# Fusion attention of a three-stage kernel: single-pass projections, the mask added by VectorE, and a new order of a batch's steps

## The chip, the cores and the metric

The kernel runs on one core of a Trainium2 chip. The metric is device time in microseconds (us) of one execution. The kernel before has a median of 4062.45 us over three runs (4056.39 to 4069.39).

## What is computed

Images (8, 3, 112, 112) become 49 patch tokens each, and 512 text tokens go through a four-layer encoder. Both are joined to 561 tokens of 192 channels for each of 8 batches. Then comes the fusion attention, the stage that the change is about, and then a mixture of 8 experts with the best 2 of each token. The attention, cut to its core:

```
h = concatenate([image_tokens, text_tokens], axis=1)          # (8, 561, 192)
x = layernorm(h)
q, k, v = split_heads(x @ W_qkv.T)                            # 12 heads of 64
dots = q @ k.T * scale[head]
dots = where(eye(561), -987654321.0, dots)                    # no token attends to itself
out  = softmax(dots) @ v
h = h + out @ W_out.T + b_out
h = h + experts(layernorm(h))                                 # top 2 of 8
```

## The kernel before

Everything is fp32 outside, and products that need fp32 accuracy are made in one of two ways. A plain fp32 matmul is one instruction that TensorE (PE) runs in several passes; the profile records it as two matmuls. A single-pass product takes float32r operands: a value is split into a rounded part `hi` and a remainder `lo`, and the products hi·hi, hi·lo and lo·hi are summed in PSUM. The scores already use this: `q_hl`, `k_hh`, `q_hm` and `k_l1` hold the parts of q and k, so a tile of scores is two products (L1360) for each of two column ranges, 256 and 306 wide. The projections of q, k and v (L1334, L1342) and the product of probabilities and values (L1378) are plain fp32.

The 561 tokens of a batch are five tiles of rows, four of 128 and one of 49. Steps of a batch, one letter each in the order string `A_ORDER` (L984):

- q: the token transposes `t` (two halves of 96 channels, L1326) and the projections `qk` of a pair of heads (L1334). ScalarE (ACT) copies the rounded part out (L1439, L1441), VectorE (DVE) the remainder (L1675, L1678), and three DMAs of the SyncE queue (SP) per pair place the copies that the two products need (L1184 to L1188).
- v: the projection of the values of one row tile (L1342), copied out by DVE (L1690).
- m and s: `max`, a 128x561 tile of scores of one head on PE with the mask added by a small bf16 matmul of `eye16` and `mask16` (L1363), then DVE's maximum of each row (L1695); `sum`, ACT's exponential in place with that maximum as its bias and the row sums as a second output (L1417).
- s also holds `lse`, the logarithm for four heads (L1423); x: `maxt`, which transposes the resulting shift (L1368), splits it and sends it by two DMAs into a row of `q_hm` (L1200).
- e: `exp`, the transposed scores with the shift in the product, and ACT's exponential into `probs` (L1453). GpSimd (POOL) zeroes the diagonal (L1264).
- p: `pv`, probabilities times values of a pair of heads (L1378), and `take`, DVE's copy of the result (L1666).
- w: the output projection (L1386). l: the layer norm. r: the routing of the batch before to experts, DVE for most of it (L1510 the gate's products).

A batch has 60 max tiles and 60 exp tiles, 12 qk jobs, 5 v jobs, 30 pv jobs. All PE jobs but pv write one of three PSUM buffers `a_ring`, used in turn; a job waits until the job three before it on the ring was read out (`Region.freed`). Every engine takes its part of the steps in the order of the string, so an engine that waits for one step holds all later ones back. The first group of four heads of the next batch is projected and its maxima are taken within the batch (`next_batch`). The program is a run-ahead (A_AHEAD), a first and a second batch, five looped batches, a last batch and a close; after it the experts' phase (`m_` names) begins.

At the start of the attention SP loads the weights (L1226), DVE sets `k_l1` to ones (L1714), POOL sets `q_hm` to zeros (L1298) and then prepares the routing (`set_route`, L1280 to L1292).

## Time and profile before

| | |
|---|---|
| median of three runs | 4062.45 us |
| profiled execution: time, span | 4068.51 us, 4066.6 us |
| encoder, to the attention's first instruction | 2244.9 us |
| PE's first matmul of the attention | 2261.7 us |
| PE's first qk job of the first batch, behind the run-ahead | 2298.4 us |
| landing of a 64 KB DMA of the encoder, median from its issue | 2.4 us |
| PE's last matmul of a probability and value product | 3606.1 us |
| share of busy time over the span | PE 91%, DVE 58%, ACT 52%, POOL 27% |

Times of rows are from the span's start. A matmul's row begins when its data begins to stream and ends, by a model, some 0.15 us after the next one may start; how long a job holds PE is therefore read from start to start of neighbouring rows. The idle time behind the bar of a group is what its engine waited just before it.

### The profile page before, as it was taken

To read this page: it belongs to the slowest core of one execution; us is meant where nothing else is said; L and a number is where in the kernel's file an instruction comes from. 1 tells how busy PE (TensorE), PEld (TensorE's weight loads), DVE (VectorE), ACT (ScalarE), POOL (GpSimd) and SP (SyncE) were. 2 spreads that over 40 slices of the span, in tenths; PEclk is the share of its full clock that TensorE was granted. 3 is DMA by queue.
4 is the path that set the end of the run, shared out by engine and by line. 5 is a ranking of instruction groups with operands and counts; after the bars stand their busy time and mean duration, and the time that the engine had idled before them with its cause. 6 is when DMAs were issued, how large, how long until landed. Compare 5 with 4: busy or idle time off the path is not lost. (4 is left out here: it accounts for less than half of the span.)

```text
span 4066.6 us, 56569 instructions
## 1 busy us (share of the span) xinstructions
PE 3693.4 (91%) x21744; PEld 2475.2 (61%) x21744; DVE 2374.0 (58%) x4486; ACT 2123.8 (52%) x3282; POOL 1112.7 (27%) x1035
## 2 busy tenths in 40 slices
PE   4899999999999999999996699999999999958998
PEld 3355555555555555555554477767666676637998
DVE  6566666666666566666652555565655656644444
ACT  0555555454545555555543475665756657523333
POOL 5132333232323333332322101102121021123444
PEclk7899999999999999999998899999999999988999
DMA  7242333333232323233317211111111111105663
GB/s 180 85 130 78 113 98 104 96 95 114 88 121 80 116 92 115 81 111 103 98 56 230 66 33 33 32 37 32 33 42 35 37 34 32 38 23 177 171 175 97
DMA packets 238732, 356.66 MB, mean 88 GB/s; under 512 B 43280, under 2 KB 137264, under 8 KB 234272
## 3 DMA queue, kind: packets, MB, share of 16 engines
q1 hardware_dynamic: 214464, 288.91, 24.4%
q0 software_dynamic: 23232, 63.36, 5.8%
q8 instruction: 173, 2.83, 0.3%
q10 hardware_dynamic: 768, 0.79, 0.1%
q14 instruction: 95, 0.78, 0.1%
HBM read 230.37 MB, written 107.36 MB: 83 GB/s over the span
## 5 line engine op out<-in xcount | busy, mean ns | idle before, releaser
L640 DVE TENSOR_REDUCE mx<-ring 128x2 f32<-128x1024 f32 x768 | 920.5, 1222 | 466.2 <-PE ring L405 459.9
L533 ACT ACTIVATE probs<-ring 128x1024 f32<-128x1024 f32 x768 | 767.0, 1024 | 438.2 <-PE ring L418 431.7
L1695 DVE TENSOR_REDUCE a_nmx<-a_ring 128x1 f32<-128x561 f32 (+1 forms) x480 | 343.6, 736 | 196.3 <-PE a_ring L1360 101.1
L1417 ACT ACTIVATE a_ring<-a_ring,a_nmx 128x561 f32<-128x561 f32 (+1 forms) x480 | 333.8, 695 | 220.3 <-DVE a_nmx L1695 218.5
L405 PE MATMUL ring<-k_stack,q_stack 48*128 48x512 f32 x1536 | 369.8, 486 | 73.5 <-DVE mx L640 40.9
L418 PE MATMUL ring<-q_stack,k_stack 64*128 64x512 f32 x1536 | 355.4, 480 | 53.4 <-DVE mx L640 39.4
L1264 POOL TENSOR_SCALAR_AFFINE_SELECT a_probs<-a_probs 128x256 f32<-128x256 f32 (+1 forms) x240 | 93.3, 389 | 1105.9 <-ACT a_probs L1453 1105.7
L432 PE MATMUL acc<-probs,vals 128*32 128x512 f32 x3072 | 377.2, 609 | 0.7 <-ACT probs L533 0.7
L1453 ACT ACTIVATE a_probs<-a_ring 128x561 f32<-128x561 f32 (+1 forms) x480 | 286.5, 636 | 170.7 <-PE a_ring L1360 168.9
L1360 PE MATMUL a_ring<-a_k_hh,a_q_hl 128*128 128x256 f32 (+1 forms) x960 | 311.6, 340 | 22.8 <-DVE a_q_hl L1675 11.3
L405 PEld LDWEIGHTS ring<-k_stack,q_stack 48*128 48x128 f32 x1536 | 147.7, 193 | 291.8 <-DVE mx L640 99.7
L418 PEld LDWEIGHTS ring<-q_stack,k_stack 64*128 64x128 f32 x1536 | 143.3, 190 | 275.6 <-issue 84.5
L1360 PE MATMUL a_ring<-a_q_hl,a_k_hh 128*128 128x256 f32 (+1 forms) x960 | 289.6, 327 | 18.6 <-ACT a_ring L1417 12.7
L478 PE MATMUL ring<-w,relu 128*128 128x192 f32 x1536 | 279.8, 333 | 1.4 <-ACT relu L540 1.4
L1378 PE MATMUL a_acc<-a_probs,a_vals 128*64 128x305 f32 (+1 forms) x1920 | 274.6, 411 | 6.0 <-POOL a_probs L1264 6.0
L1360 PE MATMUL a_ring<-a_k_l,a_q_hm 128*128 128x256 f32 (+1 forms) x960 | 271.5, 291 | 0.0
L478 PEld LDWEIGHTS ring<-w,relu 128*128 128x128 f32 x1536 | 246.4, 190 | 33.5 <-issue 31.1
L1360 PE MATMUL a_ring<-a_q_hm,a_k_l 128*128 128x256 f32 (+1 forms) x960 | 264.1, 292 | 0.0
L48 POOL TENSOR_SCALAR var_eps<-mv 128x4 f32<-128x4 f32 (+1 forms) x65 | 14.8, 228 | 841.4 <-DVE mv L575 841.3
L1360 PEld LDWEIGHTS a_ring<-a_q_hl,a_k_hh 128*128 128x128 f32 (+1 forms) x960 | 168.5, 176 | 100.9 <-ACT a_ring L1417 33.9
L1882 ACT ACTIVATE m_hid<-m_ring,m_table 128x384 f32<-128x384 f32 x186 | 107.6, 579 | 226.9 <-PE m_ring L1861 226.9
L1360 PEld LDWEIGHTS a_ring<-a_k_hh,a_q_hl 128*128 128x128 f32 (+1 forms) x960 | 171.7, 179 | 70.5 <-ACT a_ring L1417 18.1
(231 smaller groups left out, 6961.1 us busy)
## 6 DMA issues: line engine op xcount, KB each, us to landing
q_stack<-qk_scratch SPq DMA_DIRECT2D x576, 64.0 KB, 2.4
k_stack<-qk_scratch SPq DMA_DIRECT2D x576, 64.0 KB, 2.5
qk_scratch<-qk_hi SPq DMA_DIRECT2D x32, 768.0 KB, 3.6
qk_scratch<-qk_lo SPq DMA_DIRECT2D x32, 768.0 KB, 5.2
a_q_hm<-a_q_hl SPq DMA_DIRECT2D x48, 280.5 KB
a_k_hh<-a_k_hh SPq DMA_DIRECT2D x48, 280.5 KB
tokens<-h_out SPq DMA_DIRECT2D x33, 384.0 KB, 2.6
h_in<-tokens SPq DMA_DIRECT2D x32, 384.0 KB, 4.1
```

The lines of the kernel that those rows point to most:

```text
L405: last = nc.tensor.matmul(buf[:, r, :], q_st[s][terms, t, P * i:P * i + P], k_st[s][terms, t, :], start=True, stop=True)
L418: last = nc.tensor.matmul(buf[:, r, :], k_st[s][terms, t, P * kt:P * kt + P], q_st[s][terms, t, :], start=True, stop=True)
L432: last = nc.tensor.matmul(acc[g % 2][32 * hh:32 * hh + 32, :], vals[s][:, kt, 4 * (n // 2) + hh, :], probs[n % 2][:, hh, j, :], start=(n % ...
L478: last = nc.tensor.matmul(buf[:, i // 2, D * (i % 2):D * (i % 2) + D], relu[:, k2, P * i:P * i + P], w2[:, k2, :], start=(k2 == 0), stop=( ...
L533: nc.scalar.activation(probs[n % 2][:, pair:pair + 2, x // 2, :], buf[:, :, :], ACT.Exp, scale=DK ** -0.5).then_inc(act, 1)
L640: nc.vector.tensor_reduce(mx[s][:, i, :].rearrange("p (r t) -> p r t", r=2)[:, :, t], buf[:, :, :], AX, ALU.max).then_inc(dve, 1)
L1360: last = nc.tensor.matmul(flat(buf)[0:r, n0:n0 + w], a, b[:, n0:n0 + w], start=(m == 0), stop=(m == 1 and not masked))
L1378: last = nc.tensor.matmul(flat(acc)[DH * r:DH * r + DH, n0:n0 + w], vals[:, i, 2 * p + r, :], probs[i][:, r, n0:n0 + w], start=(i == 0), s ...
L1417: nc.scalar.activation(buf, buf, ACT.Exp, bias=nmx[0:r, i, h:h + 1], accum_out=sums[0:r, i, h:h + 1]).then_inc(act, 1)
L1453: nc.scalar.activation(probs[i][0:r, h % 2, :], flat(buf)[0:r, 0:N], ACT.Exp).then_inc(act, 1)
L1695: nc.vector.tensor_reduce(nmx[0:r, i, h:h + 1], flat(buf)[0:r, 0:N], AX, ALU.max, negate=True).then_inc(dve, 1)
L1882: nc.scalar.activation(hid[n % 2][:, m, :], ring[R.buffer[now]][:, 0:BLOCK], ACT.Gelu, bias=table[n % TABLES][:, BUP + m:BUP + m + 1]).the ...
```

## The change

**Projections.** `wqk` and `wv` are split once into `hi` and `lo` parts, and the transposed tokens into `x_hi` (by ACT, in place of `xT`) and `x_lo` (a new DVE subtraction, for each of the two `t` jobs). The 192 channels are packed as 128 rows and 64 rows, the remainder of the 64 sitting in rows 64 to 128, so that five single-pass products make each column range of q, k and v instead of two fp32 products.

**Mask.** The bf16 matmul is gone. DVE's maximum becomes `tensor_tensor_reduce`: it reads the scores and a slice of a bf16 tile `masks` (zeros with the scaled identity in the middle), writes the negated masked scores back to PSUM, and gives the minimum of them, the negated maximum, as a second output. ACT's `sum` then uses scale -1.

**Storage.** q and k of six pairs of heads lie in five slots in turn (`slot_of`), the shift lies in spare rows of `q_hm`, and so each `maxt` sends four DMAs instead of two. The second product of the scores takes 66 rows instead of 128. Scratch of the routing and the raw weights lie in `oT`; `take` of pairs 4 and 5 waits for the routing step `own2`.

**Order.** `A_ORDER` is another string.

**Start and end.** SP loads the projection weights in 12 pieces; ACT and DVE split the first four heads' part, POOL the rest (`split_far`); POOL sets the rows of `k_l1` and `q_hm`. The comparison `mine` moves from the close of the attention to the start of the experts' phase.

```diff
-A_ORDER = "qqvweevewemsqvmvsmmsmssqevmwsmeswreereemmsmpsmsmsmsrspermmsrspreemrserqmprmsrpesrpmrsmsrqeerlsrpperqprxemresrmsprqpremsreerelermsmrqprmsermprsmsrsmrpsqrmersmprseeremremsrspremsmepseremrmpsrsqrmemrssmrsqrseprperqxqreprmmsrsmrspereemrsmrspereerpepremrmsmrsprsmsrmmsrmsreesrmsrmmsrpmrssermprseeremrepprsemrsmrseerserpeprperxpprprr"
+A_ORDER = "qqvqqvwmeswmmsswmswmrsvqvvmermsmsrrsprreeeeeeemesmrrpsemmrsmpsmsprsmresmmmsrrspspeerermemlsprssqqqpxrrpeemresmmrrpsseerleeeememsspeperremrsmsmrpmrrsspreeerermmrmsspemsrsmqrsqrpremesrmrmmsmprsrsmrrrspsrqqsprrqqxppeeeemsmmsprrmsmssmprserepreermrmsmrrpsmrsprseeeerrrreeeememrprssreemmsmsprrrsrperreeepemmssmpsmmpsrrrrpprrpsrsrpxrr"
+SLOTS = 5
+
+def slot_of(batch, pair):
+
+    return (PAIRS * batch + pair) % SLOTS
...
-                        for k, rows in enumerate((shift_hi, shift_lo)):
-                            sp.dma_start(q_hm[DH + k:DH + k + 1, GH * g:GH * g + GH, 0:N].bitcast(F32),
-                                         rows.bitcast(F32)).then_inc(max_in[g], 16)
+                        for p in (2 * g, 2 * g + 1):
+                            first = 2 * slot_of(it + R.turn0 + next_batch(R, 2 * p), p)
+                            own = slice(2 * (p % 2), 2 * (p % 2) + 2)
+                            for k in range(2):
+                                sp.dma_start(q_hm[DH + k:DH + k + 1, first:first + 2, 0:N].bitcast(F32),
+                                             q_hm[KC + own.start:KC + own.stop, k, 0:N].bitcast(F32)).then_inc(max_in[g], 16)
...
+            def split_far():
+
+                g.wait_ge(far_in, 16 * 8)
+                nc.gpsimd.tensor_copy(part_of(wqk_hi)[:, :, :, NEAR:H2 * DH], raw_qk[:, :, :, NEAR:H2 * DH]).then_inc(far_set, 1)
+                nc.gpsimd.tensor_copy(wv_hi[:, :, :], raw_v).then_inc(far_set, 1)
...
-                        for n0, n in COLS:
-                            for c in range(2):
-                                last = nc.tensor.matmul(flat(buf)[:, n0:n0 + n], wqk[:, c, P * j:P * j + P],
-                                                        xT[:, c, n0:n0 + n], start=(c == 0), stop=(c == 1))
+                        for n0, n in COLS_E:
+                            x = slice(n0, n0 + n)
+                            for m, (w, v) in enumerate(((wqk_hi[:, 0, f], x_hi[:, 0, x]), (wqk_hi[:, 0, f], x_lo[:, x]),
+                                                        (wqk_lo[:, 0, f], x_hi[:, 0, x]), (wqk_hi[:, 1, f], x_hi[:, 1, x]),
+                                                        (wqk_lo[:, 1, f], x_hi[:, 1, x]))):
+                                last = nc.tensor.matmul(flat(buf)[:, n0:n0 + n], w, v, start=(m == 0), stop=(m == 4))
...
-                            if masked:
-                                last = nc.tensor.matmul(flat(buf)[0:r, P * i:P * i + r], eye16[0:r, 0:r],
-                                                        mask16[0:r, 0:r], start=False, stop=True)
...
-                        nc.scalar.activation(buf, buf, ACT.Exp, bias=nmx[0:r, i, h:h + 1],
+                        nc.scalar.activation(buf, buf, ACT.Exp, scale=-1.0, bias=nmx[0:r, i, h:h + 1],
...
+                    if kind == "t":
+                        c, rows = step[1], (P, D - P)[step[1]]
+                        v.wait_ge(act, R.done(it, "act", step, now + 1))
+                        low = x_lo[:, 0:N] if c == 0 else x_hi[D - P:P, 1, 0:N]
+                        nc.vector.tensor_tensor(low, flat(buf)[0:rows, 0:N], x_hi[0:rows, c, 0:N].bitcast(F32),
+                                                ALU.subtract).then_inc(dve, 1)
+                        continue
...
-                        nc.vector.tensor_reduce(nmx[0:r, i, h:h + 1], flat(buf)[0:r, 0:N], AX, ALU.max,
-                                                negate=True).then_inc(dve, 1)
+                        own = flat(buf)[0:r, 0:N]
+                        nc.vector.tensor_tensor_reduce(own, own, masks[0:r, 4 * P - P * i:4 * P - P * i + N], -1.0, LARGEST,
+                                                       ALU.add, ALU.min, nmx[0:r, i, h:h + 1]).then_inc(dve, 1)
...
-            nc.vector.memset(k_l1[:, :, :].bitcast(F32), 1.0).then_inc(ready, 1)
```

The v projection (L1342 before) gets the same five products over 384 columns.

The order of instructions shows three places. The first is ACT, in a looped batch from the second logarithm (heads 8 to 11) on. `a_probs` is written by `exp`, `a_ring,a_sums` by `sum`, `a_q_hl` and `a_k_hh` by a qk job, `a_xT` 4x561 (now `a_q_hm` 4x561) by `maxt`. Before:

```order
L1423 ACT_TABLE_LOAD
L1423 ACTIVATE a_logs<-a_sums 128x20
L1453 ACT_TABLE_LOAD
L1453 ACTIVATE a_probs<-a_ring 128x561
L1439 ACTIVATE a_q_hl<-a_ring,a_scales 64x561 x2
L1447 ACTIVATE a_xT<-a_ring 4x561
L1453 ACTIVATE a_probs<-a_ring 49x561 x2
L1417 ACTIVATE a_ring,a_sums<-a_ring,a_nmx 128x561 x2
L1441 ACTIVATE a_k_hh<-a_ring 64x561 x2
L1453 ACTIVATE a_probs<-a_ring 128x561
L1417 ACTIVATE a_ring,a_sums<-a_ring,a_nmx 128x561
```

The same place in the change:

```order
L1476 ACT_TABLE_LOAD
L1476 ACTIVATE a_logs<-a_sums 128x20
L1494 ACTIVATE a_q_hl<-a_ring,a_scales 64x561 x2
L1496 ACTIVATE a_k_hh<-a_ring 64x561 x2
L1502 ACTIVATE a_q_hm<-a_ring 4x561
L1508 ACT_TABLE_LOAD
L1508 ACTIVATE a_probs<-a_ring 128x561 x2
L1508 ACTIVATE a_probs<-a_ring 49x561 x2
L1470 ACTIVATE a_ring,a_sums<-a_ring,a_nmx 128x561 x4
L1470 ACTIVATE a_ring,a_sums<-a_ring,a_nmx 49x561
L1470 ACTIVATE a_ring,a_sums<-a_ring,a_nmx 128x561
L1508 ACTIVATE a_probs<-a_ring 128x561 x4
```

The qk and maxt copies now stand between the two table loads, and exponentials and sums come in longer runs. On PE the same batch has 28 runs of single exp jobs, 20 of single max jobs before, and 12 and 20 after; the other runs have two to eight jobs.

The second place is PE, a qk job (pair 1 of the next batch). Before, with the job before it:

```order
L1334 MATMUL a_ring<-a_xT,a_wqk 128x256 x2
L1334 MATMUL a_ring<-a_xT,a_wqk 128x305 x2
L1368 MATMUL a_ring<-a_ident,a_shift 4x128 x4
L1368 MATMUL a_ring<-a_ident,a_shift 4x49
L1334 MATMUL a_ring<-a_xT,a_wqk 128x256 x2
L1334 MATMUL a_ring<-a_xT,a_wqk 128x305 x2
```

The change:

```order
L1388 MATMUL a_ring<-a_x_hi,a_wqk_hi 128x256
L1388 MATMUL a_ring<-a_x_lo,a_wqk_hi 128x256
L1388 MATMUL a_ring<-a_x_hi,a_wqk_lo 128x256
L1388 MATMUL a_ring<-a_x_hi,a_wqk_hi 128x256
L1388 MATMUL a_ring<-a_x_hi,a_wqk_lo 128x256
L1388 MATMUL a_ring<-a_x_hi,a_wqk_hi 128x306
L1388 MATMUL a_ring<-a_x_lo,a_wqk_hi 128x306
L1388 MATMUL a_ring<-a_x_hi,a_wqk_lo 128x306
L1388 MATMUL a_ring<-a_x_hi,a_wqk_hi 128x306
L1388 MATMUL a_ring<-a_x_hi,a_wqk_lo 128x306
```

Four fp32 products, eight passes' records in the profile, become ten single-pass ones.

The third place is DVE in the run-ahead, from the first layer norm's end on. Before:

```order
L1478 TENSOR_SCALAR a_tok<-a_tok,a_mv,a_rstd 49x192
L1675 SCALAR_TENSOR_TENSOR a_q_hl<-a_ring,a_scales,a_q_hl 64x561 x2
L1678 TENSOR_TENSOR a_k_l<-a_ring,a_k_hh 64x561 x2
L1675 SCALAR_TENSOR_TENSOR a_q_hl<-a_ring,a_scales,a_q_hl 64x561 x2
L1678 TENSOR_TENSOR a_k_l<-a_ring,a_k_hh 64x561 x2
L1695 TENSOR_REDUCE a_nmx<-a_ring 128x1 x4
L1695 TENSOR_REDUCE a_nmx<-a_ring 49x1
```

The change, where ISA is the reduction and the second ISA row the read of its accumulator:

```order
L1535 TENSOR_SCALAR a_tok<-a_tok,a_mv,a_rstd 49x192
L1735 TENSOR_TENSOR a_x_lo<-a_ring,a_x_hi 128x561
L1735 TENSOR_TENSOR a_x_hi<-a_ring,a_x_hi 64x561
L1744 SCALAR_TENSOR_TENSOR a_q_hl<-a_ring,a_scales,a_q_hl 64x561 x2
L1747 TENSOR_TENSOR a_k_l<-a_ring,a_k_hh 64x561 x2
L1744 SCALAR_TENSOR_TENSOR a_q_hl<-a_ring,a_scales,a_q_hl 64x561 x2
L1747 TENSOR_TENSOR a_k_l<-a_ring,a_k_hh 64x561 x2
L1765 ISA a_ring,a_nmx<-a_ring,a_masks 128x561
L1765 ISA a_nmx 128x1
```

Each maximum is two instructions of DVE now, and two subtractions stand between the layer norm and the first qk job.

## Rows read from the trace of the kernel before

**Rows 1.** Windows: one looped batch. Window, length, busy us (instructions) by engine, clock, DMA, GB/s.

```profile
2709.10:2876.80 167.70, 161.62 (x1007) 116.81 (x1006) 99.25 (x265) 108.66 (x219) 27.02 (x46) 1.00 0.15 36
```

**Rows 2.** Timeline of PE: token transposes of two batches in turn. Start, length, instruction.

```profile
2709.14 0.82 PE L1326 MATMUL a_ring<-a_ident,a_tok 128*96 128x128 f32 x5
...
2876.77 0.82 PE L1326 MATMUL a_ring<-a_ident,a_tok 128*96 128x128 f32 x5
```

**Rows 3.** Timeline of PE: masked max jobs, then a pv job and the next max.

```profile
2760.52 0.28 PE L1360 MATMUL a_ring<-a_k_hh,a_q_hl 128*128 128x256 f32 x1
...
2760.76 0.23 PE L1363 MATMUL a_ring<-mask,eye 128*128 128x128 bf16 x1
2760.80 0.38 PE L1360 MATMUL a_ring<-a_k_hh,a_q_hl 128*128 128x306 f32 x1
2761.02 0.30 PE L1360 MATMUL a_ring<-a_k_l,a_q_hm 128*128 128x306 f32 x1
2761.16 0.28 PE L1360 MATMUL a_ring<-a_k_hh,a_q_hl 128*128 128x256 f32 x1
...
2762.48 1.17 PE L1378 MATMUL a_acc<-a_probs,a_vals 128*64 128x256 f32 x8
2763.58 0.38 PE L1360 MATMUL a_ring<-a_k_hh,a_q_hl 128*128 128x256 f32 x1
2763.80 0.28 PE L1360 MATMUL a_ring<-a_k_l,a_q_hm 128*128 128x256 f32 x1
```

**Rows 4.** Timeline of PE: one exp job and the start of the next.

```profile
2775.35 0.28 PE L1360 MATMUL a_ring<-a_q_hl,a_k_hh 128*128 128x256 f32 x1
...
2775.58 0.30 PE L1360 MATMUL a_ring<-a_q_hl,a_k_hh 128*128 128x306 f32 x1
...
2775.86 0.28 PE L1360 MATMUL a_ring<-a_q_hl,a_k_hh 128*128 128x256 f32 x1
```

**Rows 5.** Timeline of PE: a v job, a qk job and the maxt behind it.

```profile
2808.89 2.74 PE L1342 MATMUL a_ring<-a_wv,a_xT 96*128 96x384 f32 x8
...
2910.65 2.06 PE L1334 MATMUL a_ring<-a_xT,a_wqk 96*128 96x256 f32 x8
2912.54 0.73 PE L1368 MATMUL a_ring<-a_ident,a_shift 128*4 128x128 f32 x5
```

**Rows 6.** Timeline of PE in the experts' phase: single-pass products, 384 columns, five records apart.

```profile
3905.51 0.33 PE L1861 MATMUL m_ring<-m_x_hi,m_wup_lo 128*128 128x384 f32 x1
...
3906.38 0.34 PE L1861 MATMUL m_ring<-m_x_hi,m_wup_lo 128*128 128x384 f32 x1
```

**Rows 7.** Groups by line, the looped batch of Rows 1: xcount | busy, mean ns | idle before.

```profile
L1695 DVE TENSOR_REDUCE a_nmx<-a_ring 128x1 f32<-128x561 f32 (+1 forms) x61 | 43.7, 736 | 23.6 <-PE a_ring L1360 12.4 <-PE a_ring L1363 10.8
L1678 DVE TENSOR_TENSOR a_k_l<-a_ring,a_k_hh 64x561 fp32r<-64x561 f32 x12 | 8.9, 740 | 7.7 <-ACT a_k_hh L1441 7.6
L1675 DVE SCALAR_TENSOR_TENSOR a_q_hl<-a_ring,a_scales,a_q_hl 64x561 fp32r<-64x561 f32 x12 | 9.6, 802 | 9.9 <-ACT a_q_hl L1439 9.8
L1510 DVE SCALAR_TENSOR_TENSOR r_prod<-r_xw,r_gate 128x192 f32<-128x192 f32 x40 | 12.4, 355 | 0.1
L1510 DVE DVE_READ_ACCUMULATOR r_prod<-r_xw,r_gate 128x1 f32 x40 | 3.1, 78 | 0.0
L1417 ACT ACTIVATE a_ring<-a_ring,a_nmx 128x561 f32<-128x561 f32 (+1 forms) x60 | 41.7, 695 | 28.3 <-DVE a_nmx L1695 28.1
L1386 PE MATMUL a_ring<-a_wo,a_oT 128*128 128x192 f32 (+1 forms) x60 | 10.5, 327 | 0.0
```

**Rows 8.** Timeline of the attention's start, and a placing DMA of SP in a batch.

```profile
2249.06 5.68 DVE L1714 MEMSET a_k_l<- 128x6744 f32 x1 [1.35 <-issue]
2261.71 2.57 PE L1326 MATMUL a_ring<-a_ident,a_tok 128*96 128x128 f32 x10 [29.36 <-DVE a_tok L1478]
2261.72 2.77 POOL L1287 COPY r_gate<-a_vals 128x1536 f32<-128x1536 f32 x1 [1.42 <-DMA r_numbers<-in_numbers]
...
2902.57 0.65 SPq L1184 DMA_DIRECT2D a_q_hm<-a_q_hl  x1
```

More of the change, by code:

```diff
@@ L1052, in added @@
         return int(kind in {"mm": Attention.on_pe + ("pv",), "act": ("t", "sum", "lse", "maxt", "exp"),
-                            "dve": ("qk", "v", "max", "lse", "maxt", "take", "wo", "count")}[name])
+                            "dve": ("t", "qk", "v", "max", "lse", "maxt", "take", "wo", "count")}[name])
 def flat(buf):
@@ L1180, in place @@
             def place(R, it, c, p, now):
-                heads = slice(2 * p, 2 * p + 2)
+                first = 2 * slot_of(it + R.turn0 + next_batch(R, 2 * p), p)
+                heads = slice(first, first + 2)
                 if c == "q":
@@ L1324, in steps @@
                         pe.wait_ge(ln, per_batch(R, it, 15, BASE + 30))
+                        first, rows = ((0, P), (P, D - P))[c]
                         for i, r in TILES:
-                            last = nc.tensor.transpose(flat(buf)[0:KC, P * i:P * i + r], tok[0:r, i, KC * c:KC * c + KC],
+                            last = nc.tensor.transpose(flat(buf)[0:rows, P * i:P * i + r], tok[0:r, i, first:first + rows],
                                                        ident[0:r, 0:r])
@@ L1340, in steps @@
                             w = H2 * DH // 2
-                            for c in range(2):
-                                last = nc.tensor.matmul(buf[0:r, half, 0:w], xT[:, c, P * i:P * i + r],
-                                                        wv[:, c, half * w:half * w + w], start=(c == 0), stop=(c == 1))
+                            f, x = slice(half * w, half * w + w), slice(P * i, P * i + r)
+                            for m, (a, b) in enumerate(((x_hi[:, 0, x], wv_hi[:, 0, f]), (x_hi[:, 0, x], wv_lo[:, 0, f]),
+                                                        (x_lo[:, x], wv_hi[:, 0, f]), (x_hi[:, 1, x], wv_hi[:, 1, f]),
+                                                        (x_hi[:, 1, x], wv_lo[:, 1, f]))):
+                                last = nc.tensor.matmul(buf[0:r, half, 0:w], a, b, start=(m == 0), stop=(m == 4))
                     elif kind in ("max", "exp"):
@@ L1433, in steps @@
                     if kind == "t":
-                        nc.scalar.activation(xT[:, step[1], :], flat(buf)[0:KC, 0:N], ACT.Copy).then_inc(act, 1)
+                        c, rows = step[1], (P, D - P)[step[1]]
+                        nc.scalar.activation(x_hi[0:rows, c, 0:N], flat(buf)[0:rows, 0:N], ACT.Copy).then_inc(act, 1)
                     elif kind == "qk":
@@ L1455, in _ @@
             sc.sem_inc(act, BASE)
-            sc.wait_ge(fixed_in, 48)
-            sc.wait_ge(ready, 4)
+            sc.wait_ge(near_in, 64)
+            nc.scalar.activation(part_of(wqk_hi)[:, :, :, 0:NEAR], raw_qk[:, :, :, 0:NEAR], ACT.Copy).then_inc(near_hi, 1)
+            sc.wait_ge(fixed_in, 32)
+            sc.wait_ge(ready, 2)
             for R in (R_AHEAD, R_FIRST, R_SECOND):
@@ L1657, in steps @@
                         (moments, normalise)[step[1]](R, it)
+                        if R is R_AHEAD and step[1] == 0:
+                            v.wait_ge(near_hi, 1)
+                            nc.vector.tensor_tensor(part_of(wqk_lo)[:, :, :, 0:NEAR], raw_qk[:, :, :, 0:NEAR],
+                                                    part_of(wqk_hi)[:, :, :, 0:NEAR].bitcast(F32), ALU.subtract).then_inc(near_lo, 1)
                     elif kind == "lse":
@@ L1665, in steps @@
                         await_step(v, R, it, "mm", ("pv", p, 4), now)
+                        if p >= 4:
+                            await_step(v, R, it, "route", ("r", "own2"), now)
                         nc.vector.tensor_copy(oT[:, p, :], flat(acc)[:, 0:N]).then_inc(dve, 1)
-                    if kind not in ("qk", "v", "max", "maxt", "wo", "count"):
+                    if kind not in ("t", "qk", "v", "max", "maxt", "wo", "count"):
                         continue
                     buf = ring[R.buffer[now]]
+                    if kind == "t":
+                        c, rows = step[1], (P, D - P)[step[1]]
+                        v.wait_ge(act, R.done(it, "act", step, now + 1))
[3 more added lines that the diff above has]
+                        continue
                     if kind == "qk":
@@ L1807, in _ @@
             sp.dma_start(ident[:, :], dram["ident"]).then_inc(fixed_in, 16)
+            sp.dma_start(experts[:, :], dram["numbers"][0:EXPERTS].partition_broadcast(P)).then_inc(experts_in, 16)
             for n in range(NBLOCKS):
```

152 lines of the change are left out of this document (97 added, 55 removed).

## The prediction, made before the change was run

> **What bounds the kernel now.** I read the page first: PE is busy for 91% of the span, no other engine for over 58%, and the change touches the attention alone, some 1345 us from PE's first matmul at 2261.7 to its last product of values at 3606.1. Then the windows of one looped batch [rows 1]: the batch lasts 167.6 us, by the token transposes of two batches in turn [rows 2], with PE busy for 161.6 of it, ACT for 109, DVE for 99, at the full clock. So PE sets the pace, and the question is how much of its 161.6 is work.
>
> The timeline answers that, job by job, read from the start of a job to the start of the next. A masked max takes 0.64 (2760.52 to 2761.16) [rows 3], an exp, which has the same four products without a mask, 0.51 [rows 4], a pv job 1.10 [rows 3], a qk job 1.89, a v job 2.58, as eight records of 2.74 less the tail that the last record has over the step between records, 0.16 [rows 5]. The first product after an fp32 job lasts 0.22 to the next start where others last 0.12, so a switch from fp32 to single-pass costs 0.10 [rows 3, 4]. Per batch: 60 max 38.4, 60 exp 30.6, 30 pv 33.0, 12 qk 22.7, 5 v 12.9, the output projection 10.5 less five tails, 9.7 [rows 7], transposes and counts some 4 [rows 2], 40 switches 4. That is 155.3, and leaves **12.3 us a batch of waits**, of which the profile's own idle time shows half.
>
> Here the Trainium skill (Perfetto Trace Analysis, Identifying the Most-Contended Engine) has a rule: a matmul row's busy share is no measure of what TensorE has left, the share of weight loads is better. The row agrees in sign only: by the matmul row 6 us of a batch are free, by the weight loads' 116.8 some 51, and by the job sums 12; I go by the job sums, since a job's data, not its weights, fills PE here.
>
> **The change part by part.**
>
> *Mask off PE.* 480 max jobs (20 ahead, 60 in each of seven batches, 40 in the last) fall from 0.64 to the exp's 0.51: 480 x 0.13 = **62 us**. The mask alone is 0.04 from start to start; the other 0.09 is the slower product behind it [rows 3]. If that slower product came from something else, only 480 x 0.04 = 19 would go; the rows of exp jobs have it nowhere but after a wait or a switch, so I take 62.
>
> *qk.* Ten single-pass products at 0.12 and 0.14 [rows 4] are 5 x 0.26 = 1.30 in place of 1.89: 96 jobs x 0.59 = **57 us**. *v.* The experts' phase runs the same five-product form over 384 columns, five records in 0.87 [rows 6], so ten take 1.74 in place of 2.58: 40 x 0.84 = **34 us**. Nothing hides these jobs' length, since PE runs its queue in order. *Switches.* With qk and v single-pass too, the new order has 29 of them, not 40: 11 x 0.10 over about 7.5 full batches is **8 us**.
>
> *The new maximum.* DVE's plain reduction takes 0.736 us of a row tile; a sum of PSUM and SBUF of the same length 0.740, a three-operand form 0.802 [rows 7]. The new operation adds from PSUM and SBUF, reduces, and writes back to PSUM, which no row shows. From below it costs what the reduction costs, 0.74; from above I take half rate, another 0.58 for 561 elements, estimated by the slope between the rows' 0.740 for 561 and 0.355 for 192, so 1.32. I take 0.80, nearest to the three-operand row, and 0.08 for reading the accumulator [rows 7]. DVE's work in a batch then goes from 99 to some 108, with 1.5 for the two x splits (2 x 0.74), still well below PE's. The longer link from max to sum is 0.14 a tile; work of other jobs on the ring hides it, and without that cover it would be 480 x 0.14 = 67 us.
> The Trainium skill (Vector Engine (DVE) Microarchitecture Reference, Points that are easy to get wrong) says that a two-source operation with accumulator halves its rate when both sources are SBUF and not bf16. The change has one source in PSUM and one in bf16, so it would keep its rate by that rule; and the gate's products, which are of the halved form, take 0.31 us each at 192 elements (12.4 for 40) [rows 7], where half the reduction's rate would give 0.736 x 2 x 192 / 561, or 0.50, so the trace does not bear the halving out.
>
> *Waits.* Three buffers are the limit: a job may start when the one three before was read out. A max buffer is held for 0.51 on PE, some 0.2 until DVE sees it (a record's tail), 0.88, 0.70 and 0.19 more or less of ACT's exponential and its row sum [rows 7], near 2.3 us. Three max jobs followed by a pv, the pattern of the new order, give 0.51 x 2 + 1.10 = 2.1 between, so they nearly hide it; an exp buffer is held 0.51 + 0.2 + 0.64, about 1.3, and a run of exp jobs gives 1.0. Before, single max and exp jobs alternate: an exp that is ready stands behind a sum in ACT's queue that waits for DVE, and ACT's idle time of 28.3 before sums shows it [rows 7]. The new order also puts four qk copies between the two table loads of ACT where PE has qk jobs to run. From below the waits could vanish, from above double with the faster PE. I walked one stretch of the new order, from exp of heads 6 and 7 to pv of pair 4, with these durations and found 0.3 in 14 us, 2%, against 7% now; but the start of a batch and the logarithms are worse. I take 10 in place of 12.3: 2.3 x 7.5 = **17 us**.
>
> *More DMAs of the shift.* Two more issues at 0.65 [rows 8] make each `maxt` 1.3 us later. Groups 2 and 0 have over 9 us of PE work before the first exp that needs them. Group 1 has about 5.8, against some 6.6 for two copies, four issues and a landing like the encoder's 2.4: **-7 us** over seven batches.
>
> *Start.* The 5.68 us of ones on DVE stand before the layer norm [rows 8]; in their place come some 1.0 for the mask tile and 1.2 for the weights' remainder (1024 elements by the 0.74 for 561), then 0.74 for the x split, and 20 x 0.1 for the maxima ahead, and the loads arrive in more pieces. I take 0, between a gain of 4 and a loss of 6. POOL's split of the other weights, 3584 elements copied (at 2.77 for 1536 [rows 8], 6.5) and subtracted (at most twice that), lies beside the run-ahead, in which PE works until about 2298; without that cover it would cost 10. The comparison that moves into the experts' phase stands beside the first gather; the wait of `take` for `own2` is for a step that stands ahead of it in DVE's own queue; and a pair's slot is written again only after its exp jobs, in the order of PE's queue: 0 for each.
>
> Sum: 62 + 57 + 34 + 8 + 17 - 7 = 171. The profiled execution took 4068.5, 6 above the median, so 3897.5 there and **3890 us** against the median.
>
> **The rivals.**
> - *The ring takes it back.* PE is faster, DVE and ACT are not: waits of 12 go to 22 a batch. For it: sums of heads wait for DVE now (28.3 us of ACT's idle time). Against: ACT and DVE have 109 and 108 of some 145 to do. 171 - 17 - 73 = 81, some **3980**.
> - *Slower: the reduction at half rate.* If writing PSUM and reading it in one operation costs a second cycle per element, a maximum is 1.32 + 0.08 = 1.40; three of them are 4.2 beside 2.6 of PE work (three max, one pv), and three buffers can't store more: 20 x 1.6 = 32 a batch, 235 in all, so 64 more than the gain, **4125**. It decides from about 1.25 us on. Against: ACT's in-place operation on the same tile takes 0.695 with no such penalty [rows 7].
> - *The products don't get faster.* If each product of qk and v waits for its own weights (0.22 as after a switch), qk takes 2.2 and v stays near its old length: 91 of the gain turns into a loss of 30; 171 - 121 = 50, some **4010**. Against: max and exp load weights for each product too, and run at 0.12.
> - *Waits nearly vanish*, as in the walked stretch: 3 a batch, 52 more, **3838**.
>
> **How the numbers follow.** Forecast 0.70, ring 0.14, half rate 0.05, products 0.04, waits gone 0.07. The likeliest is 3890, and its own range 3845 to 3945. To leave out no more than 2 in 10 the range takes in most of the ring's case and the waits' case: 3835 to 3985. A measurement of this kernel tells about 0.3%, 12 us, from no change. Faster by more: all but the half rate and a little of the ring's case, 0.91; within it 0.03; slower 0.06.
>
> **What would show it.** In the profile after: a batch of 143 to 148 us by the token transposes; max and exp jobs both at 0.51; qk at 1.30, v at 1.74; DVE's new row near 0.80 with a read of 0.08; PE at the full clock. Wrong would be: a DVE row above 1.2, products of qk above 0.2, or a batch above 155 us with DVE or ACT named ahead of PE's waits.

## The result and the profile after

The changed kernel took 3890.63 us, the median of four runs (3879.56 to 3910.37); the kernel before 4063.09 beside it. The ratio is 0.9581, with a 95% interval of 0.9539 to 0.9623. The forecast was 3890 us, with a range of 3835 to 3985. The sum came out; several of its terms did not, and the runs below show which.

The profiled execution of the changed kernel took 3910.4 us (span 3908.6). It is 158 us shorter than the profiled one of before, in four pieces, read from the first and last PE rows of each stage:

| stretch, us | before | after | difference |
|---|---|---|---|
| start to the encoder's last product | 2232.4 | 2250.9 | +18.6 |
| to the first token transpose | 29.4 | 41.8 | +12.5 |
| to the last product of values (the attention) | 1344.8 | 1154.9 | -189.9 |
| to the end | 460.0 | 460.9 | +0.9 |

The encoder is the same code; its time differs from one profiled execution to the next (2215.1 to 2254.5 in those below). So stretches are compared below, and totals only with their intervals.

The windows of one looped batch, the row that answers to [rows 1]:

```profile
2836.28:2978.29 142.01, 141.16 (x980) 112.83 (x980) 104.27 (x327) 107.84 (x220) 27.27 (x46) 1.00 0.17 42
```

142.0 us in place of 167.6, below the 143 to 148 that the prediction named. PE's timeline in that batch, answering to [rows 2 to 5]:

```profile
2836.28 0.85 PE L1374 MATMUL a_ring<-a_ident,a_tok 128*128 128x128 f32 x5
...
2850.85 0.28 PE L1388 MATMUL a_ring<-a_x_hi,a_wqk_hi 128*128 128x256 f32 x1
...
2852.15 0.73 PE L1420 MATMUL a_ring<-a_ident,a_shift 128*4 128x128 f32 x5
...
2860.59 0.38 PE L1415 MATMUL a_ring<-a_k_hh,a_q_hl 128*128 128x256 f32 x1
...
2861.22 0.28 PE L1415 MATMUL a_ring<-a_k_hh,a_q_hl 128*49 128x256 f32 x1
...
2861.75 0.38 PE L1415 MATMUL a_ring<-a_k_hh,a_q_hl 128*128 128x256 f32 x1
...
2862.46 1.17 PE L1430 MATMUL a_acc<-a_probs,a_vals 128*64 128x256 f32 x8
2863.56 0.39 PE L1415 MATMUL a_ring<-a_q_hl,a_k_hh 128*128 128x256 f32 x1
...
2864.20 0.29 PE L1415 MATMUL a_ring<-a_q_hl,a_k_hh 128*128 128x256 f32 x1
...
2864.74 0.28 PE L1415 MATMUL a_ring<-a_q_hl,a_k_hh 128*128 128x256 f32 x1
...
2900.76 0.34 PE L1398 MATMUL a_ring<-a_wv_hi,a_x_hi 128*128 128x384 f32 x1
...
2902.51 2.11 PE L1438 MATMUL a_ring<-a_wo,a_oT 128*128 128x192 f32 x12
...
2978.29 0.84 PE L1374 MATMUL a_ring<-a_ident,a_tok 128*128 128x128 f32 x5
```

From start to start: a qk job 1.30 (2850.85 to 2852.15), a v job 1.75, an exp 0.54, a max 0.53 (2861.22 to 2861.75) without a mask. Not all begin so well: the max jobs at 2860.59, behind a pv, and at 2861.75 begin with a slower product (0.38 long), and in this batch 18 of the 60 max jobs and 13 of the 60 exp jobs have a first product of over 0.17 to the next start. From one job's start to the next job's, waits included, a max takes 0.62 on average and an exp 0.57; in the batch of before it was 0.75 and 0.68.

Groups of that batch, answering to [rows 7]:

```profile
L1765 DVE CUSTOM_DVE_ANT_0 a_ring<-a_ring,a_masks 128x561 f32<-128x561 f32 (+1 forms) x60 | 43.9, 755 | 22.4 <-PE a_ring L1415 22.2
L1470 ACT ACTIVATE a_ring<-a_ring,a_nmx 128x561 f32<-128x561 f32 (+1 forms) x61 | 42.4, 696 | 17.3 <-DVE a_nmx L1765 16.8
...
L1765 DVE DVE_READ_ACCUMULATOR2_ANT a_nmx<- 128x1 f32 (+1 forms) x60 | 8.3, 138 | 0.0
```

The new maximum's row lasts 0.755 and its read's 0.138, 0.89 where 0.88 was taken. But these rows overlap, as DVE's timeline in that batch shows:

```profile
2861.42 0.75 DVE L1765 CUSTOM_DVE_ANT_0 a_ring<-a_ring,a_masks 128x561 f32<-128x561 f32 x1 [0.31 <-PE a_ring L1415]
2862.08 0.14 DVE L1765 DVE_READ_ACCUMULATOR2_ANT a_nmx<- 128x1 f32 x1
2862.08 0.78 DVE L1765 CUSTOM_DVE_ANT_0 a_ring<-a_ring,a_masks 49x561 f32<-49x561 f32 x1
```

The read ends some 0.8 after the maximum began (2861.42 to 2862.22), and the next maximum begins 0.66 after it. ACT's idle time before row sums fell from 28.3 to 17.3.

The attention's start, DVE and POOL beside each other, then PE's first row:

```profile
2276.34 16.27 DVE L1535 TENSOR_SCALAR a_tok<-a_tok,a_mv,a_rstd 128x192 f32<-128x192 f32 x5 [1.42 <-POOL a_rstd L51]
2276.37 4.77 POOL L1344 MEMSET a_q_hm<- 4x5620 f32 x1
2281.21 1.89 POOL L1329 CAST a_wqk_hi<-a_oT 128x2048 fp32r<-128x2048 f32 x1
2283.04 1.50 POOL L1330 CAST a_wv_hi<-a_vals 128x1536 fp32r<-128x1536 f32 x1
2284.62 4.50 POOL L1332 TENSOR_TENSOR a_wqk_lo<-a_oT,a_wqk_hi 128x2048 fp32r<-128x2048 f32 x1
2289.07 3.43 POOL L1334 TENSOR_TENSOR a_wv_lo<-a_vals,a_wv_hi 128x1536 fp32r<-128x1536 f32 x1
2292.76 1.36 PE L1374 MATMUL a_ring<-a_ident,a_tok 128*128 128x128 f32 x5 [41.83 <-DVE a_tok L1535]
```

The five normalising instructions of the first batch, of 192 elements each, last 16.27 us together, and POOL's five beside them 16.1. The answer for that line gives the shortest, the median and the longest of the five in ns:

```profile
L1535 DVE TENSOR_SCALAR a_tok<-a_tok,a_mv,a_rstd x5: 1518/3461/4915, 2276.3 to 2289.2; 128x192 f32<-128x192 f32 x4, 49x192 f32<-49x192 f32 x1
```

They are POOL's 1.50, 3.43 and 4.77 and a little more: one DVE instruction for each of POOL's. The kernel before had the sign of it, in rows that the prediction did not use:

```profile
2258.98 0.96 POOL L1280 MEMSET r_xw<- 128x1040 f32 x1
2259.07 1.35 DVE L1478 TENSOR_SCALAR a_tok<-a_tok,a_mv,a_rstd 128x192 f32<-128x192 f32 x1 [1.65 <-POOL a_rstd L50]
```

The first of its five took 1.35 us, beside a POOL instruction, and a later one, of 49 rows, 0.36.

### The profile page after: what moved, and what is told of

It reads as the page before. It is cut to its first block and busy times, and to the rows that moved or that the text cites. A ratio compares the mean times of both kernels' runs of the same rounds, so it can differ in the third digit from the quotient of the medians.

```text
span 3908.6 us, 56736 instructions
## 1 busy us (share of the span) xinstructions
PE 3559.9 (91%) x21536; PEld 2463.3 (63%) x21536; DVE 2427.1 (62%) x4986; ACT 2121.4 (54%) x3283; POOL 1129.7 (29%) x1040
## 5 line engine op out<-in xcount | busy, mean ns | idle before, releaser
L1765 DVE CUSTOM_DVE_ANT_0 a_ring<-a_ring,a_masks 128x561 f32<-128x561 f32 (+1 forms) x480 | 351.8, 755 | 189.8 <-PE a_ring L1415 187.0
L406 PEld LDWEIGHTS ring<-k_stack,q_stack 48*128 48x128 f32 x1536 | 149.7, 195 | 292.4 <-DVE mx L641 94.5
L1508 ACT ACTIVATE a_probs<-a_ring 128x561 f32<-128x561 f32 (+1 forms) x480 | 274.2, 636 | 95.9 <-PE a_ring L1415 93.8
L1415 PE MATMUL a_ring<-a_k_hh,a_q_hl 128*128 128x256 f32 (+1 forms) x960 | 282.3, 317 | 8.7 <-ACT a_probs L1508 3.5
L1415 PE MATMUL a_ring<-a_k_l,a_q_hm 66*128 66x256 f32 (+1 forms) x960 | 272.7, 299 | 0.0
L1415 PE MATMUL a_ring<-a_q_hl,a_k_hh 128*128 128x256 f32 (+1 forms) x960 | 269.8, 307 | 0.7 <-DVE a_k_l L1747 0.4
L1415 PE MATMUL a_ring<-a_q_hm,a_k_l 66*128 66x256 f32 (+1 forms) x960 | 262.2, 294 | 0.0
```

Of the source, the lines that this page charges most:

```text
L406: last = nc.tensor.matmul(buf[:, r, :], q_st[s][terms, t, P * i:P * i + P], k_st[s][terms, t, :], start=True, stop=True)
L1415: last = nc.tensor.matmul(flat(buf)[0:r, n0:n0 + w], a, b[:, n0:n0 + w], start=(m == 0), stop=(m == 1))
L1508: nc.scalar.activation(probs[i][0:r, h % 2, :], flat(buf)[0:r, 0:N], ACT.Exp).then_inc(act, 1)
L1765: nc.vector.tensor_tensor_reduce(own, own, masks[0:r, 4 * P - P * i:4 * P - P * i + N], -1.0, LARGEST, ALU.add, ALU.min, nmx[0:r, i, h:h + ...
```

## The experiments

### Each part of the change, in the new order and in the old

Six kernels take one or two of the three parts (mask on DVE, single-pass projections, order) out of the changed kernel, or put the order alone on the kernel before.

Mask back on PE, new order:

```diff
+                            if masked:
+                                last = nc.tensor.matmul(flat(buf)[0:r, P * i:P * i + r], eye16[0:r, 0:r],
+                                                        masks[0:r, 4 * P:4 * P + r], start=False, stop=True)
...
-                        nc.vector.tensor_tensor_reduce(own, own, masks[0:r, 4 * P - P * i:4 * P - P * i + N], -1.0, LARGEST,
-                                                       ALU.add, ALU.min, nmx[0:r, i, h:h + 1]).then_inc(dve, 1)
+                        nc.vector.tensor_reduce(nmx[0:r, i, h:h + 1], flat(buf)[0:r, 0:N], AX, ALU.max,
+                                                negate=True).then_inc(dve, 1)
```

> The changed kernel with the mask put back as a fifth matmul of each masked max, DVE's plain reduction and the unscaled row sum with it; order, projections and start as changed. Looped batch of the changed kernel: 141.95 us. Theory (the mask costs its columns and a slower product behind it, 0.12 to 0.13 a max job): max jobs back to 0.64, batch 141.95 + 60 x 0.12 = 149 to 150, total some 58 us more than the changed kernel, ratio to the kernel before about 0.972. Rival (only the mask's own columns count, 0.04 a job): batch 144.4, ratio about 0.963. Rival (max jobs wait 0.1 us each for the ring anyway and the mask lies in that wait): batch 142 to 143, ratio 0.958 to 0.960.

Ratio 0.9706 (0.969 to 0.9722), batch 148.6. That is 6.6 a batch more, 0.11 a max job: the theory, a little under its 7.2; the two rivals (2.4 and about 0) fall.

Projections back to fp32, new order (the v job alike):

```diff
-                        for n0, n in COLS_E:
+                        for n0, n in COLS:
                             x = slice(n0, n0 + n)
...
+                            for m in range(2):
+                                last = nc.tensor.matmul(flat(buf)[:, n0:n0 + n], wqk_hi[:, m, f].bitcast(F32),
+                                                        x_hi[:, m, x].bitcast(F32), start=(m == 0), stop=(m == 1))
```

> The changed kernel with two fp32 products per half of a qk or v job in place of five single-pass ones, on the same tiles (the rounded x and weights are read, so the low part of the first 128 features is left out); order, mask and start as changed. Theory (PE's queue in order, nothing hides these jobs): qk 1.35 to 1.89 us a job, v 1.74 to some 2.5, and up to ten more switches of 0.10: 12 x 0.54 + 5 x 0.8 + 1 = 11.5 a batch, batch 153 to 154, total 85 to 95 us more than the changed kernel, ratio about 0.98. Rival (ACT and DVE are behind the rest, so longer PE jobs only take the place of waits): half of it, batch 147 to 148, ratio about 0.969.

Ratio 0.9773 (0.9757 to 0.979), batch 152.5, 10.5 more: the theory, a little below its 153 to 154. In the new order these jobs' length counts nearly in full.

The old order on the changed kernel, one line:

```diff
-A_ORDER = "qqvqqvwmeswmmsswmswmrsvqvvmermsmsrrsprreeeeeeemesmrrpsemmrsmpsmsprsmresmmmsrrspspeerermemlsprssqqqpxrrpeemresmmrrpsseerleeeememsspeperremrsmsmrpmrrsspreeerermmrmsspemsrsmqrsqrpremesrmrmmsmprsrsmrrrspsrqqsprrqqxppeeeemsmmsprrmsmssmprserepreermrmsmrrpsmrsprseeeerrrreeeememrprssreemmsmsprrrsrperreeepemmssmpsmmpsrrrrpprrpsrsrpxrr"
+A_ORDER = "qqvweevewemsqvmvsmmsmssqevmwsmeswreereemmsmpsmsmsmsrspermmsrspreemrserqmprmsrpesrpmrsmsrqeerlsrpperqprxemresrmsprqpremsreerelermsmrqprmsermprsmsrsmrpsqrmersmprseeremremsrspremsmepseremrmpsrsqrmemrssmrsqrseprperqxqreprmmsrsmrspereemrsmrspereerpepremrmsmrsprsmsrmmsrmsreesrmsrmmsrpmrssermprseeremrepprsemrsmrseerserpeprperxpprprr"
```

> The changed kernel with the table of the order as it was before; masks, projections, slots and start as changed. Theory (runs of exp jobs and three max jobs to a pv give the ring time; the job sums leave 6.8 us of waits a batch with the new order and 12.3 with the old one before): waits and 11 switches back, 5.5 + 1 = 6.5 more, batch about 148.5, total some 50 us more, ratio about 0.970. Rival (the old order on faster PE jobs waits more than it did, the forecast's ring case with 22 of waits): batch 157 to 160, total some 115 us more, ratio about 0.987. Rival (the order is worth nothing once the jobs are shorter): batch 142 to 143, ratio 0.958.

Ratio 0.9908 (0.989 to 0.9925), batches of 161.1 to 163.1, 162.2 on average. The theory, that the order is worth 6.5 a batch, fell; the ring rival (157 to 160) came nearest and was still too low. The order is worth 20.2 a batch to the shorter jobs.

The new order on the kernel before, the same line the other way round:

> The kernel before with only the table of the order replaced by the changed one: masks as matmuls, fp32 projections. Looped batch of the kernel before: 167.6 us. Theory (the order takes 5 to 6 us of waits out of a batch whatever the jobs are): batch 161 to 162.5, total 40 to 50 us less than before, ratio 0.988 to 0.990. Rival (the order was fitted to shorter jobs and pays only with them): batch 166 to 168, ratio 0.998 to 1.002.

Ratio 0.982 (0.9803 to 0.9836), batch 158.65: 9.0 less, so it is no fit to short jobs alone, and more than the theory's 5 to 6.

Two more, with the old order and one of the other parts each (the edits above, together):

> The changed kernel with the old table of the order and the mask back on PE: of the change the single-pass projections (and slots and start) are left. Batches so far: before 167.6, old order with both 162.1, new order with neither 158.65, with the projections alone 148.6, with both 141.95. Theory (the old order can't go below some 162 whatever PE's jobs last, as its waits for the row sums and the projections' copies are ACT's and DVE's): batch 161 to 164, so the projections alone already take nearly all. Rival (each part is given back by the same share, about 0.3 of it kept): 10.3 x 0.33 = 3.4 less, batch 164 to 165. Rival (the parts add where they are alone, and only together they collide): 167.6 - 10 = 157.5.

Batches 161.8 to 163.7, 163.3 on average, one run. Of the three cases it is nearest to the floor.

> The changed kernel with the old table of the order and fp32 projections (on the rounded tiles, the low part of the first 128 features left out): of the change the mask on DVE is left. Theory (a floor of the old order at some 162): 167.6 - 6.4 = 161 would lie at the floor, batch 161.5 to 164. Rival (each part keeps a third): 6.4 x 0.33 = 2.1 less, batch 165 to 166. Rival (the longer link from max to sum is worse than the mask on PE in the old order): batch above 167.6.

Batches 167.8 to 169.4, 168.5 on average, one run: 0.9 longer than before. Neither the floor nor "a third is kept" holds, but the rival that expected no gain; its reason, the longer link from max to sum, is not shown apart from the rest.

All eight combinations, the looped batch in us (mean of the last five, by the token transposes), and in brackets the attention from its first transpose to its last product of values:

| | neither | mask on DVE | projections | both |
|---|---|---|---|---|
| old order | 167.6 (1344.8) | 168.5 (1351.8) | 163.3 (1310.8) | 162.2 (1297.4) |
| new order | 158.6 (1280.2) | 152.5 (1236.0) | 148.6 (1208.4) | 142.0 (1154.9) |

The two kernels of "neither" have the storage and the start of before, all others those of the change; no run parts these from the rest. In the new order the parts add: 6.1 and 10.0 alone, 16.7 together. In the old one, of 16.7 only 5.4 are left. Part of what takes it back is PE's waiting: in a batch of 163.1 us of the old order with both parts PE's rows are idle for 10.6 us, in one of the kernel before for 6.0, in one of the changed kernel for 0.9. The two largest of the waits in the 163.1 are for row sums and for projections that DVE had yet to copy out (us in all, times, longest):

```profile
PE a_ring L1415 <- ACT a_ring L1470: 4.2, 7, 0.9
PE a_ring L1415 <- DVE a_q_hl L1744: 2.7, 3, 1.5
```

ACT's side is in the groups of row sums, first of the old order with both parts, then of the new order with neither:

```profile
L1470 ACT ACTIVATE a_ring<-a_ring,a_nmx 128x561 f32<-128x561 f32 (+1 forms) x60 | 41.8, 696 | 27.3 <-DVE a_nmx L1765 27.1
```

```profile
L1417 ACT ACTIVATE a_ring<-a_ring,a_nmx 128x561 f32<-128x561 f32 (+1 forms) x61 | 42.5, 697 | 19.7 <-DVE a_nmx L1695 18.9
```

ACT's idle time before sums goes with the order (28.3 and 27.3 in the old, 19.7 and 17.3 in the new), hardly with the jobs. That fits what the prediction read from [rows 7], ACT's queue standing at a sum whose maximum isn't there with the exp behind it ready; no run changed that alone, so it is argued and not shown. The windows of the old order's batch, whole and in two stretches of 5 us, show PE's side:

```profile
2860.09:3023.21 163.12, 152.50 (x982) 116.92 (x980) 102.42 (x327) 108.51 (x219) 26.73 (x46) 0.96 0.15 37
...
2885.00:2890.00 5.00, 3.53 (x16) 2.99 (x15) 4.29 (x11) 3.17 (x8) 0.41 (x1) 0.66 0.30 63
2890.00:2895.00 5.00, 5.00 (x27) 3.46 (x26) 1.92 (x6) 4.17 (x7) 0.00 (x0) 0.66 0.01 3
```

and PE's timeline there:

```profile
2885.06 0.31 PE L1415 MATMUL a_ring<-a_q_hm,a_k_l 66*128 66x306 f32 x1
2886.84 0.58 PE L1415 MATMUL a_ring<-a_k_hh,a_q_hl 128*128 128x256 f32 x1 [1.47 <-DVE a_q_hl L1744]
2887.21 0.42 PE L1415 MATMUL a_ring<-a_k_l,a_q_hm 66*128 66x256 f32 x1
2887.43 0.46 PE L1415 MATMUL a_ring<-a_k_hh,a_q_hl 128*128 128x306 f32 x1
```

PE waited 1.47 us for a buffer that DVE had yet to copy a projection out of. Behind the wait the products follow each other at 0.22 and 0.25 where they followed at 0.12 and 0.14: the clock had gone from 2.4 to 1.2 GHz. The granted clock is 0.66 in both stretches of 5 us, so PE had the lower level for some 6.8 us of these ten. The batches' mean granted clock is 0.96 to 0.98; at 0.97 that is at most about 5 of 162 us, on top of the wait itself. In the batch of the kernel before, with waits of 12, it was 1.00. The clock's 5 and the 4.6 of more idle time make up most of the 11.3 that the old order takes back.

### The link from max to sum

One more DVE reduction of 430 elements, then of 200, ahead of each maximum:

```diff
...
+                        nc.vector.tensor_reduce(extra[0:r, :], wqk_hi[0:r, :, 0:EXTRA // 2].bitcast(F32), AX, ALU.max).then_inc(extra_set, 1)
                         nc.vector.tensor_tensor_reduce(own, own, masks[0:r, 4 * P - P * i:4 * P - P * i + N], -1.0, LARGEST,
```

> The changed kernel with one more DVE reduction, of 430 elements out of SBUF into a spare tile, after each max's wait for PE and ahead of its own reduction: some 0.5 us more in the link from max to sum, 30 us more DVE work in a batch (104 to about 134 of 142). It stands for the half-rate rival, whose maximum was 0.5 longer than the one taken. Theory (three buffers can't hide it; the rival's price was 32 us a batch): batch 165 to 175, total 170 to 235 us more than the changed kernel, ratio 1.00 to 1.016. Rival (DVE still has 8 us to spare and the order hides the link): batch 142 to 150, ratio 0.958 to 0.972. Between: DVE's 3 x 1.17 per three max against 2.6 of PE gives 18 a batch, batch 160, ratio 0.99.

Ratio 0.9918 (0.9889 to 0.9947), batch 160.4. The rival's price (32 a batch) fell, and so did "hidden"; the case between, 18 a batch, was met at 18.5. The groups of that batch show the link, and DVE's timeline how often a maximum comes:

```profile
L1774 DVE CUSTOM_DVE_ANT_0 a_ring<-a_ring,a_masks 128x561 f32<-128x561 f32 (+1 forms) x61 | 45.0, 737 | 0.0
L1473 ACT ACTIVATE a_ring<-a_ring,a_nmx 128x561 f32<-128x561 f32 (+1 forms) x60 | 42.0, 700 | 36.6 <-DVE a_nmx L1774 36.6
...
L1773 DVE TENSOR_REDUCE a_extra<-a_wqk_hi 128x2 f32<-128x430 f32 (+1 forms) x60 | 35.6, 594 | 16.2 <-PE a_ring L1418 16.1
```

```profile
2904.28 0.74 DVE L1774 CUSTOM_DVE_ANT_0 a_ring<-a_ring,a_masks 128x561 f32<-128x561 f32 x1
...
2905.46 0.74 DVE L1774 CUSTOM_DVE_ANT_0 a_ring<-a_ring,a_masks 128x561 f32<-128x561 f32 x1
```

One every 1.18 here, 1.17 in most places.

> The changed kernel with the same additional reduction over 200 elements: 0.27 by the slope of the 430-element one (0.51 from start to start), so a max every 0.94 on DVE in place of 0.67, 120 us of DVE work in a batch. The 430-element one made the batch 160.4, 18.5 more. Theory (a threshold: DVE is behind only where three maxima on it, 3 x 0.94 = 2.8, are longer than the three max jobs and the pv, 2.6): 20 x 0.2 = 4 and little else, batch 143 to 147. Rival (no slack from the start, each us of the link counts alike): 18.5 x 0.27 / 0.51 = 10, batch 150 to 153.

Batch 147.2, 5.3 more, one run: just above the threshold's 143 to 147 and well below the 150 to 153 of a link without slack. 0.27 us cost 5.3 and 0.51 cost 18.5, so there is slack first. Both fit a simple rule: DVE's time for three maxima, from start to start, against the 2.6 us of three max jobs and a pv on PE. Two lengths don't prove it.

### The shift's DMAs

```diff
-                                sp.dma_start(q_hm[DH + k:DH + k + 1, first:first + 2, 0:N].bitcast(F32),
-                                             q_hm[KC + own.start:KC + own.stop, k, 0:N].bitcast(F32)).then_inc(max_in[g], 16)
+                                for j in range(2):
+                                    sp.dma_start(q_hm[DH + k:DH + k + 1, first + j:first + j + 1, 0:N].bitcast(F32),
+                                                 q_hm[KC + own.start + j:KC + own.start + j + 1, k, 0:N].bitcast(F32)).then_inc(max_in[g], 16)
```

> The changed kernel with the shift of a group sent by eight DMAs, one for each head and half, in place of four. Four more issues at 0.65 make the last one 2.6 us later. Theory of the forecast (a group's first exp waits for the last of them where little PE work lies between, in group 1): 1 to 3 us a batch more, total 8 to 20 us more, ratio 0.960 to 0.963. Rival (the landing is covered in every group, and the forecast's 7 us for two more issues were never there): batch 142, ratio 0.957 to 0.959.

Ratio 0.9712 (0.9691 to 0.9733), batch 151.3 on average, 9.3 more: theory and rival were both too low. What PE waited for, in one batch of 149.7:

```profile
PE a_ring L1416 <- DMA a_q_hm<-a_q_hm: 3.4, 2, 3.0
PE a_ring L1416 <- DMA a_k_hh<-a_k_hh: 2.4, 1, 2.4
```

The second is the placing of projections, queued behind the shift on SP (DVE had written the first of them by 2909.6, SP issued its DMA at 2914.76, after eight of the shift): the prediction had counted only the first. The batch's clock is 0.99 (0.97 in others). In the changed kernel's batch PE waits for no DMA at all, so its four issues cost it no wait, and there are not four more to spare.

### The start

POOL's clearing and split put behind DVE's normalisation:

```diff
             g.wait_ge(rst, BASE + 2)
+            g.wait_ge(ln, BASE + 15)
             nc.gpsimd.memset(q_hm[DH:DH + 4, :, :].bitcast(F32), 0.0).then_inc(rows_set, 1)
```

> The changed kernel with one wait added on POOL: its clearing of q_hm and its split of the other weights start after DVE has normalised the first batch's tokens. In the changed kernel the five normalising instructions took 16.27 us together, each ending with one of POOL's, against 2.50 before; from the encoder's last product to the first token transpose 41.9 us against 29.3. Theory (DVE's SBUF-to-SBUF instruction can't run while POOL holds the memory path): the five take 1.8 to 2.5 us, the stretch falls to 27 to 30 us, total 12 to 14 us less than the changed kernel, ratio about 0.955 where that has 0.958. Rival (the stretch is longer for the loads in pieces or for the weights' split on DVE): it stays above 39 us and the total within 4 us. Rival (POOL's work then lies in the run-ahead and holds that up): the stretch falls and the first batch's transposes come later by as much.

The changed kernel itself ran beside it:

> The changed kernel itself, for the runs beside it on the same chip: ratio 0.956 to 0.960, batch 141.9 to 142.1, encoder's last product to first transpose 41 to 43 us.

The timeline of the start with POOL later:

```profile
2279.95 1.53 DVE L1536 TENSOR_SCALAR a_tok<-a_tok,a_mv,a_rstd 128x192 f32<-128x192 f32 x5 [1.42 <-POOL a_rstd L51]
2281.60 4.78 POOL L1345 MEMSET a_q_hm<- 4x5620 f32 x1 [1.69 <-DVE a_tok L1536]
2281.63 2.57 PE L1375 MATMUL a_ring<-a_ident,a_tok 128*128 128x128 f32 x10 [27.12 <-DVE a_tok L1536]
...
2283.78 0.74 DVE L1736 TENSOR_TENSOR a_x_lo<-a_ring,a_x_hi 128x561 fp32r<-128x561 f32 x1 [2.30 <-ACT a_x_hi L1489]
```

The five take 1.53 us in place of 16.27, and the stretch from the encoder's last product falls to 27.1, from 41.7 in the changed kernel beside it. From the encoder's last product to the last product of values it is 1183.1 against 1196.3. The totals, 0.9544 (0.9517 to 0.9572) and 0.9563 (0.9536 to 0.9589), did not separate the two, so it ran once more:

> The changed kernel with POOL's clearing and split after the first normalisation, once more, as its profile showed the stretch from the encoder's last product to the first transpose 14.7 us shorter while the totals, which differ by the encoder's clock from run to run, did not tell it from the changed kernel. Theory: encoder's last product to the attention's last product of values 1183 us again, against 1196.4 and 1196.8 in the changed kernel's two profiles, and a ratio of 0.953 to 0.956. Rival (what the start gains, a later stretch gives back in the other runs): a ratio of 0.956 to 0.960.

Ratio 0.9503, with an interval (0.9473 to 0.9533) below both of the changed kernel's, 3867.29 us, and 1182.3 us for that stretch. In the stage the version with one wait more beats the changed kernel by 13 to 15 us both times. Of the 14.7 that the first transpose gained 1.4 are lost before the second batch's (119.2 after it, not 117.8), the last rival's effect in small.

## Why the prediction was right, and where it was not

- **New maximum, right.** 0.755 + 0.138 against 0.80 + 0.08. From start to start it takes 0.67, where the plain reduction takes 0.65, so no half rate. The Trainium skill (Vector Engine (DVE) Microarchitecture Reference, Points that are easy to get wrong) names the halved rate only for a form with two SBUF sources that are not bf16. The row agrees as far as it goes, but as the change is not of that form, it is no test of the halving.
- **Job lengths, right; their worth, only in the new order.** qk 1.30 and v 1.75 as forecast, exp and max without a wait 0.53 to 0.54, not 0.51. Mask: 62 forecast, 53.5 by the attention's length with and without it. Projections with their switches: 91 and part of 8 forecast, 81 measured. In the old order the two together gave 47.4, not 153, and the mask alone lost 7.
- **Waits and order, the step that failed.** "I take 10 in place of 12.3", 17 us, with 8 for switches, was all that the order was to give. It gives 64.6 us alone and 142.5 on the shorter jobs. By the same job sums (30.6 + 30.6 + 33.0 + 15.6 + 8.7 + 9.7 + 4 + 2.9 = 135.1, and 1.1 more for the old order's switches) the changed batch has 6.9 of waits, the old order with the new jobs 26. These waits are all that the job sums leave over, slower first products among them. So the ring rival was no rival to this change but to the change without its order, and larger than its 22. The error was to price three edits that share one ring of buffers as a sum, starting from the waits of the old order: the order's part is whatever the shorter jobs would have lost. The walk of one stretch gave 2%, the 10 of 145 are 6.9%; the batch has 4.9%, between the two. The terms named for a max buffer also add up to 2.5 us, not 2.3.
- **Shift DMAs, wrong: 0, not -7.** The landing is covered; the run with eight shows how narrowly. By its own working (6.6 less 5.8, seven times) the term was -6.
- **Start, wrong: -12.5, where the bounds were -6 and 4.** "Lies beside the run-ahead" was the failed step: POOL's clearing and split stand beside DVE's normalisation, ahead of the run-ahead, and hold it up. The price named for a lost cover, 10, was near. With POOL later the stretch takes 27.1, some 2 less than before, inside the bounds.
- **Half-rate rival, its price too high.** It added up the lengths of rows that overlap in time (1.32 + 0.08 = 1.40) and so charged 4.2 for three maxima. The maximum with 430 elements more comes every 1.17: three take 3.5 beside 2.6, which is 18 a batch by the rival's own rule; 18.5 were measured. Half rate, another 0.58 on 0.67, would come every 1.25 and cost 23 a batch by that rule, an estimate from these rows. That is near the 25.6 a batch that the change gained, so the kernel would take about the time of before, not 64 us more. No run went so far.
- **The sum.** 171 forecast. The attention gave 189.9 and the start took 12.5: 177; the medians differ by 172.5. The misses cancel: -9 for the mask, -18 for projections and switches and -12.5 for the start stand against +45 for the order with the DMAs (of the attention's 189.9 the mask's 53.5 and the projections' 81 leave 55, where 17 - 7 = 10 was taken). The total is a better hit than the working deserves.

## What to carry to other kernels

Shorter jobs on the bounding engine pay only as far as the ring behind them keeps up, so a new order and shorter jobs are priced together: work out the waits of each combination, above all of the new jobs in the old order. Where work is moved to an engine at a start, ask what its neighbour does in that very stretch, and look in the trace of before for one instruction there that is longer than its like.
